# Gated cross-attention with routed experts: context loaded a second time feature-major, zero rows in a buffer of their own, down products in plain fp32

## The diff under test

- The context is also given in DRAM as `ctx_t` (features by keys, in the key order of the kernel); each batch loads it into `ctxT`, two buffers. TensorE's context transposes and the copies by ScalarE and VectorE are gone. `dot_scale` is applied where ScalarE copies the transposed queries; the `w_input` term becomes a product of the normalised queries on VectorE, added to the exponential's bias.
- The order of the first loads changes with it: `ctxT` of batches 0 and 1 comes ahead of their row-major context.
- `empty`, the zero rows, has a buffer of its own, and the first exponential no longer waits for their store.
- The down weights are loaded as they are into `w_down`, not split; `hidT` is one fp32 copy, and the down product is four plain fp32 products a tile for twelve fp32r ones.

```diff
-        w_hi = sb("w_hi", [P, W], F32R)
-        w_lo = sb("w_lo", [P, W], F32R)
+        w_hi = sb("w_hi", [P, DOWN], F32R)
+        w_lo = sb("w_lo", [P, DOWN], F32R)
+        w_down = sb("w_down", [P, E * F])
-        ctxT = sb("ctxT", [P, K])
+        ctxT = sb("ctxT", [P, 2, K])
+        empty = sb("empty", [P, RING, ROW])
-        empty = probs[:, 0:RING * ROW].rearrange("p (t w) -> p t w", w=ROW)
...
+            def load_ctxT(i, k):
+                sp.dma_start(ctxT[:, k % 2, :], ctx_t[i * RING + k, :, :]).then_inc(ctxT_loaded[k % 2], 16)
...
                 sp.dma_start(w_raw[:, k % 2, :], w_experts[:, bass.ds(b * WC, WC)]).then_inc(w_loaded[k % 2], 16)
+                sp.dma_start(w_down[:, bass.ds(b * DC, DC)], w_experts[:, bass.ds(b * DC + DOWN, DC)]).then_inc(down_loaded, 16)
...
                 sp.wait_ge(scores_done, b + 1)
                 if k + 2 < B:
+                    load_ctxT(i, k + 2)
                     load_mask(i, k + 2)
                     load_weights(i, k + 2)
...
-                if k + 1 < B:
-                    ctxT_first(i, k + 1)
-                    act.wait_ge(negmax_done, b + 1)
-                    if k == 0:
-                        act.wait_ge(empty_stored, 16 * (T // RING))
-                    nc.scalar.activation(probs[0:Q, :], scores[0:Q, :], ACT.Exp, bias=negmax[:, k % 2:k % 2 + 1],
+                    act.wait_ge(bias_done, b + 1)
+                    nc.scalar.activation(probs[0:Q, :], scores[0:Q, :], ACT.Exp, bias=bias[:, k % 2:k % 2 + 1],
...
+            def input_dot(i, k):
+                b = i * RING + k
+                dve.wait_ge(xn_done, b + 1)
+                nc.vector.scalar_tensor_tensor(out=dot_in[:, :], in0=xn[:, k % 2, :], scalar=1.0, in1=wi_row[:, :],
+                                               op0=ALU.mult, op1=ALU.mult, accum_out=dot[:, k % 2:k % 2 + 1]).then_inc(dot_done, 1)
...
-                    nc.vector.tensor_scalar(negmax[:, s], rowmax[:, s], -1.0, None, ALU.mult).then_inc(negmax_done, 1)
+                    dve.wait_ge(dot_done, b + 1)
+                    nc.vector.tensor_scalar(negmax[:, s], rowmax[:, s], dot[:, s], -1.0, ALU.add, ALU.mult).then_inc(negmax_done, 1)
+                    dve.wait_ge(negmax_done, b + 1)
+                    nc.vector.tensor_tensor(bias[:, s], negmax[:, s], dot[:, s], ALU.add).then_inc(bias_done, 1)
-                if k + 1 < B:
-                    ctxT_rest(i, k + 1, 1)
-                    ctxT_rest(i, k + 1, 2)
...
-                if 0 <= k - 1 < T:
-                    dve.wait_ge(hidT_hi_done, n)
-                    nc.vector.tensor_tensor(hidT_lo[:, (k - 1) % 2, :], hidT_ps, hidT_hi[:, (k - 1) % 2, :].bitcast(F32),
-                                            ALU.subtract).then_inc(hidT_lo_done, 1)
...
-                if k + 1 < B:
-                    transpose_ctx(i, k + 1)
...
-                    nc.tensor.matmul(y_ps, hidT_hi[:, o, at], hi, start=(c == 0), stop=False)
-                    nc.tensor.matmul(y_ps, hidT_hi[:, o, at], lo, start=False, stop=False)
-                    last = nc.tensor.matmul(y_ps, hidT_lo[:, o, at], hi, start=False, stop=(c == FC - 1))
+                    last = nc.tensor.matmul(y_ps, hidT[:, o, c * P:(c + 1) * P], w_down[:, bass.ds(e * F + c * P, P)],
+                                            start=(c == 0), stop=(c == FC - 1))
```

More of the change, by code:

```diff
@@ L40, in key_order, with build @@
     return rows, starts
-def build(nc, x, ctx, mask, g_xattn, g_ffn, w_input, dot_scale, w_router, w_experts, out):
+def build(nc, x, ctx, ctx_t, mask, g_xattn, g_ffn, w_input, dot_scale, w_router, w_experts, out):
     B, Q, D = x.shape
@@ L49, in build @@
     FC = F // P
-    WC = W // B
     UP, DOWN = E * F, 2 * E * F
+    WC, DC = DOWN // B, E * F // B
     rows, starts = key_order(K)
@@ L92, in build @@
         maskb = sb("maskb", [Q, 2, K])
-        wi_col = sb("wi_col", [P, 1])
         ds_col = sb("ds_col", [P, 1])
@@ L98, in build @@
         w_raw = sb("w_raw", [P, 2, WC])
-        w_hi = sb("w_hi", [P, W], F32R)
-        w_lo = sb("w_lo", [P, W], F32R)
+        w_hi = sb("w_hi", [P, DOWN], F32R)
+        w_lo = sb("w_lo", [P, DOWN], F32R)
+        w_down = sb("w_down", [P, E * F])
         ctx_sb = sb("ctx_sb", [P, RING, CHUNKS, D])
-        ctxT = sb("ctxT", [P, K])
+        ctxT = sb("ctxT", [P, 2, K])
+        wi_row = sb("wi_row", [Q, D])
+        dot_in = sb("dot_in", [Q, D])
+        dot = sb("dot", [Q, 2])
+        bias = sb("bias", [Q, 2])
         scores = sb("scores", [P, K])
@@ L167, in build @@
         rowT_lo = sb("rowT_lo", [P, 2, P], F32R)
-        hidT_hi = sb("hidT_hi", [P, 2, F], F32R)
-        hidT_lo = sb("hidT_lo", [P, 2, F], F32R)
+        hidT = sb("hidT", [P, 2, F])
+        empty = sb("empty", [P, RING, ROW])
         mask_rows = scores[0:B, :]
-        empty = probs[:, 0:RING * ROW].rearrange("p (t w) -> p t w", w=ROW)
         silu = [probs[:, n * F:(n + 1) * F] for n in range(2)]
@@ L190, in build @@
         w_loaded = [sem(f"w_loaded{s}") for s in range(2)]
+        down_loaded = sem("down_loaded")
         w_hi_done = sem("w_hi_done")
@@ L205, in build @@
         qT_done = sem("qT_done")
-        ctxT_raw = sem("ctxT_raw")
-        ctxT_act = sem("ctxT_act")
-        ctxT_dve = sem("ctxT_dve")
+        ctxT_loaded = [sem(f"ctxT_loaded{s}") for s in range(2)]
+        dot_done = sem("dot_done")
+        bias_done = sem("bias_done")
         scores_raw = sem("scores_raw")
@@ L247, in build @@
         hidT_raw = sem("hidT_raw")
-        hidT_hi_done = sem("hidT_hi_done")
-        hidT_lo_done = sem("hidT_lo_done")
+        hidT_done = sem("hidT_done")
         y_raw = sem("y_raw")
@@ L324, in load_weights @@
                 sp.dma_start(w_raw[:, k % 2, :], w_experts[:, bass.ds(b * WC, WC)]).then_inc(w_loaded[k % 2], 16)
+                sp.dma_start(w_down[:, bass.ds(b * DC, DC)], w_experts[:, bass.ds(b * DC + DOWN, DC)]).then_inc(down_loaded, 16)
             sp.dma_start(mask_rows, mask).then_inc(mask_raw, 16)
             sp.dma_start(x_all[:, 0:1, :], x[0:1, :, :].rearrange("b q d -> q b d")).then_inc(x_first, 16)
-            load_ctx(0, 0)
+            load_ctxT(0, 0)
             sp.dma_start(x_all[:, 1:B, :], x[1:B, :, :].rearrange("b q d -> q b d")).then_inc(x_rest, 16)
@@ L331, in _ @@
             sp.dma_start(mask_scaled, mask_rows).then_inc(mask_stored, 16)
-            load_ctx(0, 1)
+            load_ctxT(0, 1)
             sp.wait_ge(mask_stored, 16)
             load_mask(0, 0)
+            load_ctx(0, 0)
             load_mask(0, 1)
+            load_ctx(0, 1)
             load_weights(0, 0)
@@ L340, in _ @@
             for t in range(0, T, RING):
-                sp.dma_start(slots[t * P:(t + RING) * P, :].rearrange("(t p) w -> p t w", p=P), empty).then_inc(empty_stored, 16)
+                sp.dma_start(slots[t * P:(t + RING) * P, :].rearrange("(t p) w -> p t w", p=P), empty[:, :, :]).then_inc(empty_stored, 16)
             load_weights(0, 1)
@@ L408, in _ @@
                                     base=0, pattern=[[-1, P]], channel_multiplier=1).then_inc(identity_done, 1)
-            link(nc.gpsimd.memset(empty, 0.0))
+            link(nc.gpsimd.memset(empty[:, :, :], 0.0))
             nc.gpsimd.iota(empty[:, :, D + 1:D + 2].bitcast(I32), pattern=[[P, RING], [1, 1]], base=PAIRS,
@@ L522, in _ @@
         def _(act):
-            act.dma_start(wi_col[:, :], w_input.rearrange("o d -> d o")).then_inc(small_loaded, 16)
+            act.dma_start(wi_row[:, :], w_input[0, :].partition_broadcast(Q)).then_inc(small_loaded, 16)
             act.dma_start(ds_col[:, :], dot_scale.rearrange("(d o) -> d o", o=1)).then_inc(small_loaded, 16)
@@ L529, in _ @@
             nc.scalar.activation(tanh_g[:, :], gates_in[:, :], ACT.Tanh).then_inc(tanh_done, 1)
[L531 to L536, removed]
             def copy_qT(i, k):
@@ L540, in copy_qT @@
                 act.wait_ge(qT_raw, b + 1)
-                nc.scalar.activation(qT[:, k % 2, :], ring_ps[0][:, GROUP * Q:GROUP * Q + Q], ACT.Copy).then_inc(qT_done, 1)
+                nc.scalar.activation(qT[:, k % 2, :], ring_ps[0][:, GROUP * Q:GROUP * Q + Q], ACT.Copy,
+                                     scale=ds_col[:, 0:1]).then_inc(qT_done, 1)
             def copy_probsT(i, k, g):
@@ L574, in step @@
                     nc.scalar.activation(w_hi[:, bass.ds(b * WC, WC)], w_raw[:, k % 2, :], ACT.Copy).then_inc(w_hi_done, 1)
-                    act.wait_ge(negmax_done, b + 1)
-                    if k == 0:
-                        act.wait_ge(empty_stored, 16 * (T // RING))
-                    nc.scalar.activation(probs[0:Q, :], scores[0:Q, :], ACT.Exp, bias=negmax[:, k % 2:k % 2 + 1],
+                    act.wait_ge(bias_done, b + 1)
+                    nc.scalar.activation(probs[0:Q, :], scores[0:Q, :], ACT.Exp, bias=bias[:, k % 2:k % 2 + 1],
                                          accum_out=rowsum[:, k % RING:k % RING + 1]).then_inc(probs_done, 1)
             copy_qT(0, 0)
```

(38 more changed lines are left out.)

## What the kernel has to compute

```python
xn  = layernorm(x)                                       # [B, Q, D]
att = einsum('bqd,od->bqo', xn, w_input) \
    + einsum('bqd,bkd->bqk', xn * dot_scale, ctx) - 1e30 * mask[:, None, :]
x   = x + tanh(g_xattn) * (softmax(att, -1) @ ctx)
z   = layernorm(x)
p   = softmax(z @ W_router.T);  gates, idx = top_k(p, 2);  gates /= gates.sum(-1)
y   = sum over the two experts e of gate_e * ((silu(z @ Wg[e].T) * (z @ Wu[e].T)) @ Wd[e].T)
out = x + tanh(g_ffn) * y
```

## Where the time went without the edit

| what | value |
|---|---|
| time, median of 3 runs | 379.38 us (374.28 to 386.11) |
| the profiled execution: its own time, and its span | 376.22 us, 374.3 us |
| busy in the span: PE, PEld, DVE, ACT, POOL | 78%, 64%, 47%, 38%, 37% |
| mean granted TensorE clock, share of full | 0.908 |
| moved by DMA | 40.71 MB, mean 109 GB/s |
| 80 to 120 us (attention): PE, DVE, ACT, POOL busy | 38.69, 26.57, 23.47, 17.70 us of 40; clock 1.00 |
| 260 to 300 us (experts): PE, DVE, ACT, POOL busy | 39.07, 18.63, 18.01, 10.76 us of 40; clock 1.00 |
| score products, first and last start | 18.8 and 172.7 us |
| first exponential's wait for the zero rows' store | 17.2 us, once |

### Its profile

One profiled execution on the slowest core, in us unless ns is written; L12 is line 12 of the kernel. 1 busy time (PEld: TensorE's weight loads), 2 busy tenths in 40 slices (PEclk: granted clock), 3 DMA queues, 4 the chain that ended last, 5 costly groups with the idle time before them and its releaser, 6 DMA issues.

```text
span 374.3 us, 6933 instructions
## 1 busy us (share of the span) xinstructions
PE 293.0 (78%) x1900; PEld 240.9 (64%) x1901; DVE 176.0 (47%) x475; ACT 142.3 (38%) x323; POOL 137.3 (37%) x191
## 2 busy tenths in 40 slices
PE   0371199999999987997645699899999989999810
PEld 0230188887777857785633588788888878888700
DVE  1230146766665586564113754545454447445302
ACT  1110256665555544165202144334444443444300
POOL 2311023455443344078862047772322322232220
PEclk9997589999999997799955899999999999999955
DMA  6899949888887884471120012221111321112022
GB/s 136 213 234 177 192 127 217 212 197 206 206 203 190 214 188 131 98 201 29 29 52 0 14 36 70 58 66 35 35 42 35 102 56 36 37 35 74 21 79 66
DMA packets 25776, 40.71 MB, mean 109 GB/s; under 512 B 3820, under 2 KB 19180, under 8 KB 25756
## 3 DMA queue, kind: packets, MB, share of 16 engines
q1 hardware_dynamic: 22220, 36.15, 40.9%
q0 software_dynamic: 2816, 4.30, 3.8%
q10 hardware_dynamic: 720, 0.01, 0.1%
HBM read 32.58 MB, written 7.86 MB: 108 GB/s over the span
## 4 chain that ended last, share of the span: by engine, by line
PE 49%; DMA 21%; DVE 8%; issue 7%; POOL 6%; SPq 6%; ACT 2%; DVEq 0%; POOLq 0%; ACTq 0%
DMA maskb<-mask_scaled 8%; PE psum L910 7%; PE psum L979 6%; SPq L341 5%; DMA results<-ctx_sb,dest 4%; PE psum L980 4%; PE psum L882 4%; PE psum L981 4%; PE psum L990 4%; PE psum L1005 4%; PE psum L1004 4%; PE psum L1003 4%; POOL slots L473 3%; DMA slots<-probs 3%; PE psum L869 3%
## 5 line engine op out<-in xcount | busy, mean ns | idle before, releaser
L508 POOL DMA_INDIRECT results<-ctx_sb,dest x40 | 38.9, 971 | 96.6 <-DVE dest L811 77.3
L459 POOL TENSOR_TENSOR w_lo<-w_raw,w_hi 128x768 fp32r<-128x768 f32 (+1 forms) x16 | 29.1, 1817 | 85.9 <-ACT w_hi L574 85.9
L814 DVE SCALAR_TENSOR_TENSOR scores<-probs,row_in,psum 128x512 f32<-128x512 f32 x40 | 29.9, 747 | 51.5 <-ACT probs L599 51.5
L910 PE MATMUL psum<-probsT,ctx_sb 120*128 120x100 f32 (+1 forms) x384 | 50.7, 293 | 3.0 <-DVE x_all L656 2.8
L910 PEld LDWEIGHTS psum<-probsT,ctx_sb 120*128 120x128 f32 (+1 forms) x384 | 48.2, 207 | 3.4 <-DVE x_all L656 3.4
L1003 PE MATMUL psum<-w_hi,hidT_hi 128*128 x160 | 45.5, 284 | 1.6 <-issue 1.0
L882 PE MATMUL psum<-ctxT,qT 128*100 128x512 f32 (+1 forms) x96 | 43.9, 595 | 2.7 <-DVE ctxT L640 2.7
L599 ACT ACTIVATE probs<-psum 128x512 f32<-128x512 f32 x40 | 23.9, 597 | 55.6 <-PE psum L981 55.6
L1005 PE MATMUL psum<-w_hi,hidT_lo 128*128 x160 | 44.0, 275 | 0.0
L1004 PE MATMUL psum<-w_lo,hidT_hi 128*128 x160 | 44.0, 275 | 0.0
L687 DVE CUSTOM_DVE_ANT_0 scores<-psum,maskb 100x1444 f32<-100x1444 f32 x16 | 26.6, 1662 | 32.7 <-ACT probs L579 15.8
(11 more groups left out here) (110 smaller groups left out, 491.3 us busy)
## 6 DMA issues: line engine op xcount, KB each, us to landing
ctx_sb<-in_ctx SPq DMA_DIRECT2D x16, 720.0 KB
maskb<-mask_scaled SPq DMA_DIRECT2D x16, 564.1 KB
w_raw<-in_w_experts SPq DMA_DIRECT2D x16, 384.0 KB, 11.4
slots<-probs SPq DMA_DIRECT2D x10, 260.0 KB, 10.1
row_in<-slots SPq DMA_DIRECT2D x40, 65.0 KB, 1.8
ctx_sb<-results SPq DMA_DIRECT2D x2, 800.0 KB
out<-x_all SPq DMA_DIRECT2D x2, 400.0 KB
x_all<-in_x SPq DMA_DIRECT2D x1, 750.0 KB
```

The costliest lines, as they stand in the source:

```text
L459: nc.gpsimd.tensor_tensor(w_lo[:, bass.ds(b * WC, WC)], w_raw[:, k % 2, :], w_hi[:, bass.ds(b * WC, WC)].bitcast(F32), ALU.subtract).then_ ...
L508: nc.gpsimd.indirect_dma_start(results, bass.IndirectOffsetOnAxis(ap=dest[:, s:s + 1], axis=0), y_sb[:, s, :], None).then_inc(y_stored[s], 16)
L814: nc.vector.scalar_tensor_tensor(out=hidden[k % 2], in0=silu[k % 2], scalar=row_in[:, s, D:D + 1], in1=up_ps[k % 2], op0=ALU.mult, op1=ALU ...
L910: last = nc.tensor.matmul(attn_ps[:, 0:Q], ctx_sb[0:rows[c], k % RING, c, :], probsT[0:rows[c], c, :], start=(c == 0), stop=(c == CHUNKS - 1))
```

## Forecast, written ahead of the run

Attention was to become DMA-bound, while TensorE was nearly full in the expert stage. From 379 us, plus 10 in attention, minus 16 in the experts, came 373, or 375 with some clock loss; 8 times in 10 between 361 and 391.

## Timing with the edit

Slower: a run takes 2.6% more time than it did.

| | before | changed |
|---|---|---|
| median of 10 runs | 377.3 us (374.2 to 386.1) | 392.5 us (382.5 to 398.7) |
| ratio to before | | 1.026, 95% interval 1.017 to 1.035 |
| profiled execution: time, span | 376.2, 374.3 us | 389.4, 387.6 us |
| last batch's score product starts (its first instruction) | 170.6 us | 202.4 us |
| batch pace: starts of the score products of batches 3 and 12, difference by nine | 8.44 us (60.27 to 136.19) | 11.01 us (69.60 to 168.73) |

The runs of one kernel differ by several per cent, and the ratio compares only those within 1.5% of each kernel's fastest, so it is smaller than the ratio of the two medians, 1.040.

A forecast was written before the change was run, and what follows sets the result against it.

The forecast's parts named there:

- 10 us lost in attention: Attention stage: becomes DMA-bound by the added context load, so the last score product starts about 10 us later (0 to 20).
- 16 us won in the expert stage: Expert stage: eight down-product instructions for twelve save 14 us over 40 tiles; VectorE's dropped subtraction perhaps 2 us more.
- 2 us for the clock: Whole kernel: some loss where TensorE's clock falls while it waits for loads, taking 373 us to 375.
- their rate: Attention loads: 204 GB/s over busy share 0.82 suggests 249 GB/s; 43 MB at 235 to 245 end near 175 to 185 us.
- The pace before: Attention stage before the change: a batch takes 9.1 us, from one score product at 109.97 us to the next at 119.08.
- The slower case that was named: Attention: queue stays at 204 GB/s, a batch takes 12 us, attention ends 30 us later, 393 us; slower overall given 0.23.
- The start: First exponential: its 17 us wait for the zero rows only turns into time for loads queued behind them.

## Afterwards

### Why the prediction was wrong

The prediction was 375 us (361 to 391), the sum of 10 us lost in attention and 16 us won in the expert stage, and 2 us for the clock. The kernel took 392.5 us in the median, against 377.3 before; the ratio of the result is 2.6% more (1.7 to 3.5%).

**The main cause** is the second load of the context, 0.74 MB a batch. With TensorE kept at work by 12 idle transposes a batch (of the identity, read by nobody), the kernel takes 359.9 us without those loads and 390.2 us with them: 30 us, and a batch's pace goes from 8.40 to 11.38 us. Against that the down products in plain fp32 win 19 us (357.6 us with this half of the change alone, 376.6 us before). The difference, 11 us, is about the loss that was measured (10 us by the ratio, 15 us between the medians).

**The expert stage was right.** Twelve instructions of the down product were said to become eight that take 1.0 to 1.1 us, and to save 14 us on TensorE and 16 in all. The eight take 0.90 us, and the stage from the first gate product to the end fell from 172.0 to 158.6 us in the changed kernel and to 157.9 us with this half alone. Where the attention is left as it was, the experts also start 5.1 us sooner; the lighter split of the weights, which the sum left out, may be the reason, but no run shows it apart.

**The loads were seen, and their rate was put too high; this step failed.** That the attention stage would become DMA-bound was said, and a batch was put at 9.8 to 10.7 us; it takes 11.0. The forecast itself was bytes over a rate: 43 MB at 235 to 245 GB/s, so that the loads end at 175 to 185 us for 168 before, and the last score product comes 10 us later. The bytes were right: the changed kernel had moved 43.0 MB by 200 us. The rate was not: this is 215 GB/s. With it the same sum gives 200 us, 32 us later, and the last score product came 31.8 us later (202.4 against 170.6 us).

- Where the rate came from: 204 GB/s at a share of 0.82 was taken to mean 249 GB/s at a full share. The changed kernel moved 206, 218 and 226 GB/s in its windows of 40 us from 40 us on, at shares of 0.92, 0.84 and 0.86. Where the features (the context's second, feature-major copy) were issued ahead of the row-major context, so that more lay in the queue, the share between 80 and 120 us rose to 0.90 and the rate fell to 209 GB/s. A busy share below one was no reserve. By the Trainium skill, "DMA: Bandwidth & Descriptors", section Specifications, the limit of the HBM for one core is about 358 GB/s; an estimate from that page would be 2.45/0.358 = 6.8 us a batch, and loads that never bind. No window of 40 us that was read from these runs came above 238 GB/s, and the measurement decides.
- The pace before: 9.1 us a batch was read from one interval of the trace (109.97 to 119.08 us). From batch 3 to batch 12 the mean is 8.44 us, so a batch lost 2.6 us and not 0.7 to 1.6. This made the batch's loss look small, but it is no term of the sum.
- Where the 31.8 us lie: 6.0 us are there when batch 2 is scored (58.3 against 52.3 us), 26.6 us are added up to batch 12, and the last three batches give 0.7 us back.

The slower case that was named, a queue that stays at 204 GB/s with 12 us a batch and 393 us in all, is close to what came about.

**TensorE's clock was taken for a small loss, and without the loads it is a large one.** The context transposes had stood in a wait: after the last transposed probabilities TensorE needs `xn2T`, which ScalarE copies behind four other copies, 1.1 us later. With the transposes gone TensorE idles there, its granted clock between 80 and 120 us is 0.83 where the added loads are left out (1.00 before), and single score or attention products take up to 5.2 us for 2.6 to 2.9. 12 idle transposes in that place bring the clock back to 1.00 and the time from 372.3 to 359.9 us, 12 us. So taking 1.46 us of work off a busy TensorE gained nothing: at full clock a batch takes 8.40 us without the context transposes, their place filled with idle ones, and 8.44 us with them. With the added loads the clock costs nothing measurable (390.2 us with idle transposes, 392.5 us without): what it gives back is waited for at the loads. The Trainium skill, "TensorE: Matmul & The Clock Gate", section "What's actually happening", has it that "the default state is throttled, and activity releases the throttle", with the array at 1.2 or 2.4 GHz. The trace agrees: the same score product takes 5.13 us at a granted clock of 0.50 and 2.59 us at 1.00.

**The start.** The zero rows no longer hold up the first exponential, which waited 17.2 us, but the features of batch 2 are issued behind their stores, and its score product starts at 58.3 us (52.3 before). With the stores spread over the first ten batches it starts at 41.0 us, but the pace is then 11.64 us, and the kernel takes 381.6 us, still slower than before (1.006 to 1.026). The order of the first loads is a part of the loss, not its main cause.

**What stays open:** why the engines deliver no more than 205 to 238 GB/s in these stretches. Part of the highest rates is the zero rows: without their packets of 520 bytes, the traces show 209 GB/s between 40 and 160 us in the changed kernel, 213 with the zero rows' stores spread, 210 with idle transposes and 201 with the features issued earlier. So the rate hardly depended on the order. With the features issued earlier, the packets of 5,776 bytes took longer (a mean of 374 ns for 331 in that stretch), which may point beyond the queue. But the kernel before has 354 ns there, for its masks alone and at 185 GB/s, and whether the limit is the memory's side or the buffers', no run here tells.

### What to carry to other kernels

Before trading an engine's work for bytes, take the pace from many batches, and take the rate from what the DMA engines have moved, not from that rate divided by their busy share. Work removed from TensorE pays only if what follows can start sooner; where it filled a wait for another engine, the wait stays, and the clock can fall with it. Two changes in one kernel are timed apart: here one half won 19 us and the other lost about 30.

### What the runs showed of the hardware that was not expected

Twelve fp32 transposes a batch whose output is not read made a kernel 12 us faster (372.3 to 359.9 us), as the granted clock between 80 and 120 us rose from 0.83 to 1.00. Before that, TensorE's waits there were only 1.1 us in a batch of 9.6 us. And the DMA engines' busy share and their rate parted ways: 0.84 with 218 GB/s, 0.90 with 209 GB/s, for the same transfers in another order.
